# Ten tiles of the last image copied within DRAM early, and only their chosen patches rewritten at the end

## The diff under test

While the first image is scored, SyncE also issues ten transfers from input to output in DRAM: tiles 4 to 13 of the last image. After the last ranking, the other six tiles (15, 14, 0 to 3) are finished by VectorE as twelve half tiles in seven slots; five of them are loaded after the ranking. Of the ten copied tiles, only the chosen patches are read (by indirect DMA with a list of row numbers, a row being one patch of one partition, 4 KB), finished by ScalarE, and written over the copy. Tiles 12 and 13 are still in their buffers and are not read again. A patch that isn't chosen has a row number out of bounds, and its row is left out of the transfer. GpSimd issues these transfers, one for each tile and patch column: 64 that gather and 80 that scatter. GpSimd also writes the row numbers once, and VectorE adds the mask to them.

```diff
+ROWS = IMAGES * TILES * PARTS * COLS
+NOT_A_ROW = 2 * ROWS
+SPARSE_FIRST, SPARSE_END = 4, LAST - 1
+SPARSE = SPARSE_END - SPARSE_FIRST
+SPARSE_PAIRS = [(SPARSE_END - 2, SPARSE_END - 1), *((t, t + 1) for t in range(SPARSE_FIRST, SPARSE_END - 2, 2))]
+DENSE = [(LAST, 0), (LAST, 1), (LAST - 1, 0), (LAST - 1, 1), *((t, h) for t in range(SPARSE_FIRST) for h in range(2))]
+DENSE_SLOTS, DENSE_LAG = 7, 2
+assert SPARSE_PAIRS[0] == (LAST - RING, LAST - RING + 1) and SPARSE == 2 * (LOOPED - 2) + RING + 1
...
+        dense_slots = [kept[:, 0:HALF], kept[:, HALF:], ring[2][:, 0:HALF], ring[2][:, HALF:],
+                       *(slot[:] for slot in again)]
+        row_numbers = pair[0][:, 0, 0:TILES * COLS].bitcast(INT32)
+        rows = pair[1][:, 0, 0:TILES * COLS].bitcast(UINT32)
+        x_rows = x.rearrange("t p (w f) -> (t p w) f", w=COLS)
+        out_rows = out.rearrange("t p (w f) -> (t p w) f", w=COLS)
...
+            def number_rows():
+                pool.wait_ge(place_free[PAIR_A], 2 * TILES * IMAGES + CREDIT_PLACE)
+                nc.gpsimd.iota(row_numbers.rearrange("p (t w) -> p t w", w=COLS),
+                               pattern=[[PARTS * COLS, TILES], [1, COLS]],
+                               base=NOT_A_ROW + (IMAGES - 1) * TILES * PARTS * COLS,
+                               channel_multiplier=COLS).then_inc(numbers_ready, 1)
+            def gather_tile(t, b, turn):
+                pool.wait_ge(sparse_scattered[b], 16 * COLS * turn)
+                for w in range(COLS):
+                    row = rows[:, t * COLS + w:t * COLS + w + 1]
+                    nc.gpsimd.indirect_dma_start(patch(ring[b], w), None, x_rows,
+                                                 bass.IndirectOffsetOnAxis(ap=row, axis=0), bounds_check=ROWS - 1,
+                                                 oob_is_err=False).then_inc(sparse_gathered[b], 16)
+            def scatter_tile(t, b, turn):
+                for w in range(COLS):
+                    row = rows[:, t * COLS + w:t * COLS + w + 1]
+                    pool.wait_ge(sparse_finished, COLS * (2 * turn + b) + w + 1)
+                    nc.gpsimd.indirect_dma_start(out_rows, bass.IndirectOffsetOnAxis(ap=row, axis=0),
+                                                 patch(ring[b], w), None, bounds_check=ROWS - 1,
+                                                 oob_is_err=False).then_inc(sparse_scattered[b], 16)
             image_tiles(0)
             with pool.Fori(1, IMAGES) as image:
                 image_tiles(image)
+            number_rows()
+            pool.wait_ge(copied, 16 * SPARSE)
+            pool.wait_ge(rows_ready, 1)
+            for turn, tiles in enumerate(SPARSE_PAIRS):
+                if turn:
+                    for b in range(2):
+                        gather_tile(tiles[b], b, turn)
+                for b in range(2):
+                    scatter_tile(tiles[b], b, turn)
+            for b in range(2):
+                pool.wait_ge(sparse_scattered[b], 16 * COLS * len(SPARSE_PAIRS))
...
+            def copy_tile(tile):
+                sp.dma_start(out[bass.ds(tile, 1)].rearrange("a p f -> (a p) f"),
+                             x[bass.ds(tile, 1)].rearrange("a p f -> (a p) f")).then_inc(copied, 16)
...
             with sp.Fori(1, LOOPED - 1) as g:
                 for u in range(RING):
                     load_ahead(0, g, u)
+                    if u < 2:
+                        copy_tile(base + g * 2 + (SPARSE_FIRST - 2 + u))
             for u in range(RING + 1):
                 load_ahead(0, LOOPED - 1, u)
+                copy_tile(base + SPARSE_END - RING - 1 + u)
             with sp.Fori(1, IMAGES - 1) as image:
                 image_loads(image, False)
             image_loads(IMAGES - 1, True)
 
-            base = TILES * (IMAGES - 1)
-            def refill(n):
-                b = n % BUFFERS
-                if n == 0:
-                    sp.wait_ge(kept_stored, 32 * (IMAGES - 1) + 16 + CREDIT_STORED)
-                sp.wait_ge(finished_stored[b], 16 * (n // BUFFERS + 1))
-                load_tile(base + n + 2, buffers[b], refilled[b])
-            def finish_again(q, count):
-                sp.wait_ge(finished, count)
-                store_half(base + q // 2, q % 2, again[q % SLOTS][:], again_stored[q % SLOTS])
-            sp.wait_ge(finished, 1)
-            store_half(base + LAST, 0, kept[:, 0:HALF], kept_stored)
-            sp.wait_ge(finished, 2)
-            store_half(base + LAST, 1, kept[:, HALF:PIX], finished_stored[0])
-            for n in range(1, BUFFERS):
-                sp.wait_ge(finished, n + 2)
-                store_tile(base + order[n], buffers[n], finished_stored[n])
-                refill(n - 1)
-            for q in range(SLOTS):
-                finish_again(q, BUFFERS + q + 2)
-            load_again(IMAGES - 1, 0, SLOTS, 1)
-            counted = BUFFERS + SLOTS + 1
-            for n in range(REFILLS):
-                sp.wait_ge(finished, counted + n + 1)
-                store_tile(base + n + 2, buffers[n % BUFFERS], finished_stored[n % BUFFERS])
-                if n + BUFFERS - 1 < REFILLS:
-                    refill(n + BUFFERS - 1)
-            finish_again(SLOTS, counted + REFILLS + 1)
-            for b in range(BUFFERS):
-                sp.wait_ge(finished_stored[b], 16 * (1 + len(range(b, REFILLS, BUFFERS))))
+            def store_dense(n):
+                t, half = DENSE[n]
+                sp.wait_ge(dense_finished, n + 1)
+                store_half(base + t, half, dense_slots[n % DENSE_SLOTS], dense_stored[n % DENSE_SLOTS])
+            def load_dense(n):
+                t, half = DENSE[n]
+                slot = n % DENSE_SLOTS
+                sp.wait_ge(dense_stored[slot], 16 * (n // DENSE_SLOTS))
+                sp.dma_start(dense_slots[slot], x[base + t, :, half * HALF:(half + 1) * HALF])\
+                    .then_inc(dense_loaded[slot], 16)
+            for n in range(len(DENSE)):
+                store_dense(n)
+                if DENSE_SLOTS <= n - DENSE_LAG + DENSE_SLOTS < len(DENSE):
+                    load_dense(n - DENSE_LAG + DENSE_SLOTS)
+            for slot in range(DENSE_SLOTS):
+                sp.wait_ge(dense_stored[slot], 16 * len(range(slot, len(DENSE), DENSE_SLOTS)))
             for slot in range(SLOTS):
-                sp.wait_ge(again_stored[slot],
-                           16 * (2 * LOOPED * (IMAGES - 1) + (2 if slot == 0 else 1)) + CREDIT_STORED)
-            sp.wait_ge(kept_stored, 32 * (IMAGES - 1) + 16 + CREDIT_STORED)
+                sp.wait_ge(again_stored[slot], 16 * 2 * LOOPED * (IMAGES - 1) + CREDIT_STORED)
+            sp.wait_ge(kept_stored, 32 * (IMAGES - 1) + CREDIT_STORED)
+            sp.wait_ge(copied, 16 * SPARSE)
...
+            def finish_sparse(t, b):
+                for w in range(COLS):
+                    v = patch(ring[b], w)
+                    nc.scalar.activation(v, v, ACT.Identity, scale=coef[:, t, 0, w:w + 1],
+                                         bias=coef[:, t, 1, w:w + 1]).then_inc(sparse_finished, 1)
...
+            act.wait_ge(coef_ready, IMAGES)
+            for turn, tiles in enumerate(SPARSE_PAIRS):
+                for b in range(2):
+                    if turn:
+                        act.wait_ge(sparse_gathered[b], 16 * COLS * turn)
+                    finish_sparse(tiles[b], b)
...
+                if last:
+                    dve.wait_ge(numbers_ready, 1)
+                    nc.vector.scalar_tensor_tensor(out=rows, in0=mask_bank, scalar=-float(NOT_A_ROW), in1=row_numbers,
+                                                   op0=ALU.mult, op1=ALU.add).then_inc(rows_ready, 1)
...
-            def finish(t, pixels, first=0, columns=COLS):
-                for j in range(columns):
+            def finish_dense(n):
+                t, half = DENSE[n]
+                pixels = dense_slots[n % DENSE_SLOTS]
+                for j in range(HALF_COLS):
+                    w = half * HALF_COLS + j
                     v = pixels[:, j * AREA:(j + 1) * AREA]
-                    w = first + j
-                    done = nc.vector.tensor_scalar(v, v,
-                                                   coef[:, bass.ds(t, 1), 0, w:w + 1].rearrange("p a w -> p (a w)"),
-                                                   coef[:, bass.ds(t, 1), 1, w:w + 1].rearrange("p a w -> p (a w)"),
+                    done = nc.vector.tensor_scalar(v, v, coef[:, t, 0, w:w + 1], coef[:, t, 1, w:w + 1],
                                                    ALU.mult, ALU.add)
-                done.then_inc(finished, 1)
-            for half in range(2):
-                finish(LAST, kept[:, half * HALF:(half + 1) * HALF], half * HALF_COLS, HALF_COLS)
-            for n in range(1, BUFFERS):
-                finish(order[n], buffers[n][:])
+                done.then_inc(dense_finished, 1)
 
             loads = 2 * LOOPED * (IMAGES - 1)
-            for q in range(SLOTS):
```

(32 more changed lines are left out.)

## The program it belongs to

```python
def _L0_conv_ref(x):                      # x is _gn(x) here; P = 32
    k = max(1, int(PROP * C))             # 128 of 256 channels
    s = W_GRAD * _grad_mag(x) + W_ACT * jnp.abs(x)
    sp = s.reshape(n, C, nh, P, nw, P).mean(axis=(3, 5))
    sp = sp.reshape(n, C, num_patches)
    order = jnp.argsort(-sp, axis=1)
    ranks = jnp.argsort(order, axis=1)
    mask = (ranks < k).astype(x.dtype)
    mask_sp = mask.reshape(n, C, nh, nw)[:, :, :, None, :, None]
    out = (x.reshape(n, C, nh, P, nw, P) * mask_sp).reshape(n, C, H, W)
    return out
...
x = x + _L0_conv_ref(_gn(x))              # _gn: 32 groups of 8 channels
```

## The kernel as it stood

| | |
|---|---|
| median of 3 runs | 2076.01 us (2075.11 to 2076.4) |
| profiled execution, own time | 2073.52 us |
| its span | 2071.8 us |
| busy: PE, DVE, ACT, POOL | 66%, 76%, 74%, 64% |
| DMA | 776.53 MB, mean 375 GB/s |
| HBM read / written | 507.51 MB / 268.44 MB |
| chain that ended last | DMA 51%, ACT 15%, issue 10%, PE 8%, DVE 8% |

### One profiled run, no edit

One profiled execution on the slowest core, in us unless ns is written; L12 is line 12 of the kernel. 1 busy time (PEld: TensorE's weight loads), 2 busy tenths in 40 slices (PEclk: granted clock), 3 DMA queues, 4 the chain that ended last, 5 costly groups with the idle time before them and its releaser, 6 DMA issues.

```text
span 2071.8 us, 16156 instructions
## 1 busy us (share of the span) xinstructions
PE 1373.3 (66%) x3528; PEld 673.3 (33%) x3528; DVE 1571.7 (76%) x2160; ACT 1538.2 (74%) x2357; POOL 1321.6 (64%) x894
## 2 busy tenths in 40 slices
PE   5899899786787778676777778776777778300000
PEld 2444444343333334333333334333333334100000
DVE  7988888888777877799778887988778787861322
ACT  4999999897889888998798889997798889400000
POOL 7999899587677766578676667677676667300000
PEclk9999999888888888888888888898988888655555
DMA  6744555199999999999999999999999999699999
GB/s 251 337 183 199 206 243 213 61 369 433 430 429 432 432 434 428 388 370 434 426 431 431 434 429 432 394 395 424 429 432 432 434 428 378 289 420 430 432 430 389
DMA packets 41239, 776.53 MB, mean 375 GB/s; under 512 B 4576, under 2 KB 4576, under 8 KB 4576
## 3 DMA queue, kind: packets, MB, share of 16 engines
q1 hardware_dynamic: 41184, 775.96, 88.5%
HBM read 507.51 MB, written 268.44 MB: 375 GB/s over the span
## 4 chain that ended last, share of the span: by engine, by line
DMA 51%; ACT 15%; issue 10%; PE 8%; DVE 8%; DVEq 2%; POOL 2%; SPq 1%; ACTq 1%; POOLq 0%
DMA again<-in_x_dram 40%; ACT again L653 8%; DMA out_dram<-ring 7%; PE vertical L557 4%; DMA ring<-in_x_dram 4%; PE vertical L559 3%; ACT thrown L705 3%; DVE stats L742 3%; DVEq L733 2%; ACT vertical L699 2%; DVE largest L935 1%; DVE ring L994 1%; SPq L404 1%; DVE vertical L756 1%; ACT pair L693 1%
## 5 line engine op out<-in xcount | busy, mean ns | idle before, releaser
L557 PE MATMUL vertical<-ring,plus 128*128 128x512 f32 (+1 forms) x1200 | 666.8, 640 | 305.6 <-ACT vertical L699 305.3
L273 POOL TENSOR_TENSOR pair<-ring 128x960 f32<-128x960 f32 x360 | 638.7, 1795 | 30.5 <-DVE scratch L913 21.9
L559 PE MATMUL vertical<-ring,minus 128*128 128x512 f32 (+1 forms) x1200 | 633.1, 611 | 0.0
L742 DVE BATCH_NORM_STATS2 stats<-ring 128x6 f32<-128x512 f32 x960 | 582.4, 678 | 24.2 <-DMA ring<-in_x_dram 12.8
L705 ACT ACTIVATE thrown<-ring,record 128x1024 bf16<-128x1024 f32 x480 | 548.1, 1142 | 8.8
L653 ACT ACTIVATE again<-again,coef 128x1024 f32<-128x1024 f32 x360 | 416.1, 1227 | 166.4 <-DMA again<-in_x_dram 166.4
L769 DVE TENSOR_REDUCE sums<-pair 128x2 f32<-128x1920 f32 (+1 forms) x212 | 455.0, 2146 | 83.7 <-POOL pair L273 83.1
L279 POOL TENSOR_TENSOR pair<-ring 128x960 f32<-128x960 f32 x120 | 269.5, 2246 | 296.1 <-DVE sums L769 272.2
L557 PEld LDWEIGHTS vertical<-ring,plus 128*128 128x128 f32 x1200 | 240.6, 212 | 578.3 <-ACT vertical L699 364.5
L559 PEld LDWEIGHTS vertical<-ring,minus 128*128 128x128 f32 x1200 | 250.2, 208 | 296.6 <-issue 296.6
L699 ACT ACTIVATE vertical<-vertical 128x960 f32<-128x960 f32 x320 | 303.5, 949 | 25.0 <-PE vertical L559 25.0
(11 more groups left out here) (103 smaller groups left out, 1117.2 us busy)
## 6 DMA issues: line engine op xcount, KB each, us to landing
ring<-in_x_dram SPq DMA_DIRECT2D x66, 4096.0 KB, 23.3
again<-in_x_dram SPq DMA_DIRECT2D x94, 2048.0 KB, 15.2
out_dram<-again SPq DMA_DIRECT2D x94, 2048.0 KB, 14.4
out_dram<-ring SPq DMA_DIRECT2D x10, 4096.0 KB, 39.0
kept<-in_x_dram SPq DMA_DIRECT2D x7, 4096.0 KB, 23.5
out_dram<-kept SPq DMA_DIRECT2D x8, 2048.0 KB, 9.7
out_dram<-kept SPq DMA_DIRECT2D x3, 4096.0 KB, 33.4
ring<-in_x_dram SPq DMA_DIRECT2D x4, 1024.0 KB, 7.9
```

The source lines that it names most:

```text
L273: return nc.gpsimd.tensor_tensor(part.rearrange("p (r c) -> p r c", r=PATCH), xs[:, w, :, 2:], xs[:, w, :, 0:PATCH - 2], ALU.subtract)
L557: nc.tensor.matmul(v[:, first:end], plus[:], xs[:, first + 2 * PATCH:end + 2 * PATCH], start=True, stop=False)
L559: done = nc.tensor.matmul(v[:, first:end], minus[:], xs[:, first:end], start=False, stop=True)
L742: nc.vector.bn_stats(stats[:, k, :], buffer[:, k * BN:(k + 1) * BN])
```

## Forecast, written ahead of the run

GpSimd's 144 indirect issues were taken to bound the last stage: 194 us plus 10 is 204, saving 64 of 268 us, less 5 for the first image, so 2076 - 59 = 2017 us, range 1978 to 2095.

## On the chip

New time over old: 0.9961, so close to no change.

| | before | after |
|---|---|---|
| median | 2076.01 us (2075.11 to 2077.53, 5 runs) | 2067.82 us (2067.51 to 2068.78, 5 runs) |
| span of the profiled execution | 2071.8 us | 2066.0 us |
| last coefficients written | 1803.4 us | 1805.3 us |
| from there to the end | 268 us | 261 us |
| HBM read / written | 507.5 / 268.4 MB | 549.5 / 310.4 MB |

The ratio after to before is 0.9961, 95% interval 0.9949 to 0.9972: faster by 0.4%, which is 8 us where the prediction had 59.

A forecast was written before the change was run, and what follows sets the result against it.

The forecast's parts named there:

- That is 194 us: Last stage: GpSimd issues all 144 indirect transfers in order at a guessed 1.35 us each, 194 us, longer than DMA's 176.
- What bounded the kernel before: After the last coefficients at 1803.43 us, DMA bounds: 268.2 us move about 112 MB at 418 GB/s, VectorE busy 94 us.
- The price of an indirect issue: GpSimd, last stage: guessed 1.35 us an issue, between 0.33 us (SyncE issue) and 1.795 us (whole GpSimd operation).
- The 176 us of DMA: Last stage: 25.2 MB stored, 10.5 MB reloaded, 37.7 MB scattered and gathered, together 73.4 MB at 418 GB/s, 176 us.
- The copies moved into the first image: First image: 42 MB copied while DMA is half idle, about 100 to 200 us of some 170 free; 5 us allowed.
- The 10 us for the first patch and the last landing: Last stage: 10 us added to GpSimd's 194 us of issues, giving 204 us.
- The way to slower: Last stage: an issue of 2.0 us gives 288 + 10 us, plus 5, 2111 us; chance of slower 0.20.
- The time for an issue of 1.0 us: Last stage: at 1.0 us an issue DMA binds instead of GpSimd, and the time is near 1990 us.

## Afterwards

### Why the prediction was right in its direction and wrong in its size

The prediction was 2017 us in a range of 1978 to 2095; measured were 2067.82 us. The direction held; of 59 us forecast 8 came.

The main cause is in one step: "That is 194 us, more than the 176 of DMA; with 10 us for the first patch and the last landing, 204 us." It took GpSimd's issues and the DMA work as two loads side by side, of which the longer one sets the end, and left out that GpSimd's two buffers tie the issues to landings that the dense traffic delays. The last stage took 261 us: 144 issues of 1.29 us are 186, the two waits for scatters to land 58.8, one wait for the first gathered patches 6.4, and about 10 us lie before the first issue and behind the last. With the stores and loads of the six dense tiles (those that are stored whole) left out, the kernel took 2001.19 us in the one execution measured, no issue waited for a landing, and the 144 issues stood in 186 us. With the same dense transfers spread over the stage it took 2032.15 us and the waits for landings fell from 58.8 to 20.4 us; with them cut into 4 KB packets it took 2045.01 us and the waits were 18.3 us. The cause of the missing gain is therefore the burst of dense 16 KB packets at the start of the stage, which alternate one for one with GpSimd's packets (652 against 654 in 25 us) and keep GpSimd waiting for its buffers, at a time when its issues are the scarce resource. No run gave GpSimd a third buffer, so that part of the chain, the reuse of two buffers, is read from the timeline and from the code, not from an edit.

The other steps:

- What bounded the kernel before, DMA after the last coefficients, held: 268 us at a DMA share of 0.98.
- The price of an indirect issue, guessed at 1.35 us, was 1.29 us. The guess had only weak bounds from the trace before (0.33 us for an issue by SyncE, 1.795 us for a whole GpSimd operation), and that it came so near is in part luck; it isn't what missed.
- The 176 us of DMA were too few: bytes over a rate leaves out what rows of 4 KB and rows left out cost. From the share of GpSimd's queue (5.3% of 2066 us, 110 us for 37.85 MB) and 35.7 MB at about 430 GB/s (83 us) the work is 193 us; without the dense traffic that share was 5.6% of 1999.5 us, 112 us, for the same rows. Beside the 186 us that 144 issues of 1.29 us take, DMA would have been the longer of the two loads by 7 us, and the same sum would have given 203 us instead of 204. So an issue priced 8 us too high in all and a DMA load 17 us too low nearly cancelled: the forecast would have stayed at 2017 us, and this isn't what missed it either.
- The copies moved into the first image, for which 5 us were allowed, came at nearly the rate of a load (112 us of DMA time for 42 MB, or 374 GB/s). The last coefficients came 1.9 us later than before, and in five other kernels with these copies between 0.8 us earlier and 2.0 us later, so the copies cost 2 us at most, and that can't be told from the spread.
- The 10 us for the first patch and the last landing were about right: 2.5 us before the first issue and 6.6 us behind the last.
- The way to slower, an issue of 2.0 us, didn't occur; beside VectorE's operations an issue took 1.14 us instead of 0.96 to 1.0.
- The time for an issue of 1.0 us, near 1990 us, left out the 10 us that the main sum adds: 268 - 186 = 82 us saved, less 5, gives 1999 us.

The Trainium skill, "DMA: Bandwidth & Descriptors", section "Queues, rings and completion order", says that a DMA engine goes round between the queues that have work, a packet at a time, and puts typically 9 to 17 descriptors into such a packet. The trace agrees that the queues take turns. It differs on the unit: the records, one for each row or signal, stand 652 to 654, never more than 6 apart on 16 engines from 1832 to 1896 us, and 631 to 632 with dense transfers of only two rows and one signal on each engine beside indirect ones of nine records, so here the turn is one row or one signal.

### What to carry to other kernels

Where two queues share the DMA engines, reckon turns, not bytes: a queue of small rows gets one packet for each packet of the other, so a transfer of n packets on an engine lands after about n times the other's packet time. If the engine that issues the small transfers also waits for their landings to reuse buffers, keep the large packets from coming in a burst in front: spreading them gave 36 us here, cutting them to the small rows' size 23 us. And when two loads are said to overlap, look for the buffer that ties one to the other before taking the larger of the two.

### What the runs showed of the hardware

- A row that is left out of an indirect transfer because its number is out of bounds still passes the queue: 144 packets a transfer with half of the rows chosen and with all. With all of them chosen the share of GpSimd's queue was 9.0% of 2087 us instead of 5.3% of 2066 us for the same 20,736 packets, which makes a row left out some 0.14 us of one engine's time cheaper than one of 4 KB. It still takes a turn of its own beside another queue: with all rows chosen, 16 of the queue's 144 transfers needed 107 us to land beside the dense ones, with half of them 92 us.
- An indirect transfer of 128 rows occupied GpSimd for 0.96 to 1.14 us (the first one 1.31) and came every 1.27 to 1.45 us where nothing was waited for, with 0.26 MB; with 0.52 MB 109 of them came in 140 us, 1.28 us each.
- A copy within DRAM, 4 MB at a time, held the DMA engines not much longer than a load of the same bytes (374 GB/s of bytes copied beside 418 to 428 for loads and stores).
- Transfers of 32 partitions moved 254 to 329 GB/s at a full DMA share where those of 128 partitions moved 381 to 428.
